# Gathers and scatters without a bounds check in a four-layer graph network (gather, segment sum, dense update)

## The chip, the cores and the metric

One NeuronCore of a Trainium2 chip (trn2) runs the whole program. The metric is the device time of one execution in microseconds, lower is better. The time before is the median of three runs. All times of the trace come from one further execution that was taken by the hardware profiler.

## The reference

The input is x, 50,000 nodes with 256 float32 features each, and 25,000 edges (src, dst, and one of 16 relation types). Four layers follow one another, each of the form

```python
x = layernorm(x + layer(x))
```

```python
# L0: mean over incoming edges, two dense products
out = relu(mean_aggregate(x, src -> dst) @ W_l.T + b_l + x @ W_r.T) + x
# L1: two relational convolutions; per relation r a mean over its edges, then a block-diagonal product
out = x @ root + bias + sum over r of blockdiag(W[r]) applied to mean over edges of type r
# L2: h = x @ W + b, mean of h over outgoing edges
# L3: a graph convolution with symmetric norm, relu, then a graph attention convolution, relu
```

Every layer needs two irregular accesses: a row of the node table for each edge, and for each node the sum over its edges.

## The kernel before

**Edges are sorted first.** Two lists of the 25,000 edges (padded to 25,600 = 128 partitions x 200), one ordered by dst and one by src, come from a radix sort of two passes (`sort_pass`, "lo" at digit 0 and "hi" at digit 1). Each pass handles 200 tiles of 128 edges in each list, 400 in all. For a tile the vector engine makes a one-hot of the digit, TensorE counts, the vector engine takes the rank (L533), ScalarE copies the record (L546) and the target index (L548), and GpSimd scatters 128 records of 16 B to the DRAM table by an indirect DMA (L610). The loop has eight slots, and a slot's buffers are free when its scatter has landed.

**Then six pairs of an edge pass and a node pass** (e0 and n0 to e5 and n5, called at L1430 to L1446; the attention weights are computed between n4 and e5).

`edge_pass` runs over 200 tiles of 128 edges with eight slots. GpSimd waits until the slot's message has been taken, then gathers 128 rows of the node table by an indirect DMA (L796); ScalarE multiplies them by the edge weight (L852); the vector engine adds each to the running sum of its segment (L898), and SyncE stores the sums to `seg`. e0 and e3 also turn and multiply each tile on TensorE (L948). e1 and e2 have the relation weights: TensorE spreads them, the vector engine multiplies (L877), and TensorE sums (L967), where for every second tile GpSimd first halves the product (`halve`, L805). After the last tile, one row per partition that a segment carries over is gathered, corrected and scattered back (L822, L827); there an index beyond the table marks a row that must be left alone.

`node_pass` runs over 65 batches of 768 nodes (six rows in each of 128 partitions) and one rest of 80 nodes. For each batch GpSimd waits until the buffer set is free (`batch_done`, four sets) and issues six indirect DMAs that gather each node's segment sum from `seg` (L1088); SyncE loads the node rows by plain DMAs (L1078). TensorE transposes (L1106) and multiplies (L1118), ScalarE copies the transposed rows out (L1131), and the vector engine combines (L1201 to L1215), takes the statistics (L1232, L1240) and raises `batch_done` (L1242). ScalarE normalises (L1144) and stores (L1155). n4 and n5 have one more step ahead of TensorE, `join` (L1180 to L1187), in which the vector engine adds the gathered sum to the node's own row; its order is written out by hand: join of batch n + 3, combine of batch n + 1, means of batch n. The rest batch gathers 80 rows with one DMA.

`attention` gathers two rows of `y3` for each edge tile, by source and by destination (L1345), and the vector engine takes three weighted sums of them.

**What sets the order around the change.** All indirect DMAs are issued by GpSimd, which writes their descriptors in software and in program order. A wait stands ahead of each gather of an edge pass and of each group of six in a node pass; in `sort_pass` there are two and an explicit no-op. Each indirect DMA takes one index per partition from a column of an index tile. The indices are bounded beforehand on the vector engine: the gather indices of the sorted lists by `min` with N - 1 when the records are made, the destination by `min` with N - 1 in `prepare`, the segment ends and the sort's targets by their arithmetic. Handed-over bounds are held in a register of GpSimd, which one MOVE on GpSimd's queue fills ahead of each DMA.

Of the kernel before, what the change touches and what calls it, by code (L numbers as in the profile page):

```python
# [24 lines left out]
P = 128  # L25
# [23 lines left out]
def gnn_kernel(nc, A, out):  # L49
    x_in = A["x"]  # L50
    N, D = x_in.shape
    E = A["src"].shape[0]
    T = -(-E // (P * SLOTS)) * SLOTS
    EP = P * T
# [14 lines left out]
    with ctx:  # L69
        def sb(name, shape, dt=F32, stack=ctx):  # L70
            return stack.enter_context(nc.sbuf_tensor(name, shape, dt))

        def counter(name):
            return Counter(ctx.enter_context(nc.semaphore(name)))
# [72 lines left out]
        gathered = [counter(f"gathered{k}") for k in range(SLOTS)]  # L147
        scattered = [counter(f"scattered{k}") for k in range(SLOTS)]
# [231 lines left out]
        def sort_pass(name, digit, targets):  # L380
# [16 lines left out]
            with ExitStack() as tmp:  # L397
# [8 lines left out]
                out_rec = sb(f"outrec_{name}", [P, SLOTS, 4], F32, tmp)  # L406
# [21 lines left out]
                @block.sync  # L428
                def _(sp):
                    if digit:  # L430
                        for j in range(LISTS):
                            for c in range(2):
                                sp.dma_start(stage[0:TH, j, c, :], sorted_lo[j][1:EP + 1, :].rearrange("(c q p) f -> c q (p f)", c=2, p=P)[c]).then_inc(load[0].sem, 16)
                    else:
                        sp.wait_ge(ready.sem, ready.at(1))
                        for i, src in enumerate(columns):
                            sp.dma_start(raw[0:FULLP, i, :], src[0:FULLP * T].rearrange("(p t) -> p t", t=T)).then_inc(load[0].sem, 16)
                            if RESTE:
                                sp.dma_start(raw[FULLP:FULLP + 1, i, 0:RESTE], src[FULLP * T:E].rearrange("(a t) -> a t", a=1)).then_inc(load[0].sem, 16)
                        sp.wait_ge(ends_ready.sem, ends_ready.at(1))  # L440
                        for j, e in enumerate((ends_d, ends_s)):
                            for h in range(2):
                                sp.dma_start(e[h * P * 256:(h + 1) * P * 256, :].rearrange("(p c) a -> p (c a)", p=P), end_row[:, 2 * j + h, :]).then_inc(cleared.sem, 16)
                        sp.wait_ge(cleared.sem, cleared.at(64))

                        for o, e in ((ed, ends_d), (es, ends_s)):
                            sp.dma_start(o.ends[:, 0:NBATCH * R].rearrange("p (n r) -> p n r", r=R),
                                         e[0:NBATCH * BATCH, :].rearrange("(n p r) a -> p n (r a)", p=P, r=R)).then_inc(cleared.sem, 16)
                            sp.dma_start(o.ends[0:REST, NT - 1:NT], e[NBATCH * BATCH:N, :]).then_inc(cleared.sem, 16)
                        sp.wait_ge(cleared.sem, cleared.at(64 + 64))  # L450
# [151 lines left out]
                @block.gpsimd  # L602
                def _(pool):
                    with pool.Fori(0, ROUNDS) as i:
                        for t, j in ORDER:
                            k = j * TURNS + t
                            pool.wait_ge(record_ready[k].sem, record_ready[k].at(i + 1))
                            pool.wait_ge(to_ready[k].sem, to_ready[k].at(i + 1))
                            pool.nop(nofuse=True)
                            pool.indirect_dma_start(  # L610
                                out=targets[j][:, :], out_offset=bass.IndirectOffsetOnAxis(ap=to[:, k:k + 1], axis=0),
                                in_=out_rec[:, k, :], in_offset=None, bounds_check=EP, oob_is_err=False).then_inc(scattered[k].sem, 16)
                    for k in range(SLOTS):
                        pool.wait_ge(scattered[k].sem, scattered[k].at(16 * ROUNDS))
                for k in range(SLOTS):
# [141 lines left out]
        def edge_pass(name, o, table, tw, seg, aw, weight, matrix=None, bias=None, rel=None, with_aux=False, without=None):  # L757
# [6 lines left out]
            with ExitStack() as tmp:  # L764
# [17 lines left out]
                def before_slot(c, k, i, n=BUFS):  # L782

                    q = c[(k - n) % SLOTS]
                    return q.sem, q.at(i + (k >= n))
# [5 lines left out]
                @block.gpsimd  # L791
                def _(pool):
                    def gather(n):
                        i, k = divmod(n, SLOTS)
                        pool.wait_ge(msg_ready[k].sem, msg_ready[k].at(i))
                        pool.indirect_dma_start(  # L796
                            out=rows[:, k, :], out_offset=None, in_=table[:, :],
                            in_offset=bass.IndirectOffsetOnAxis(ap=o.gather[:, n:n + 1], axis=0),
                            bounds_check=N - 1, oob_is_err=False).then_inc(gathered[k].sem, 16)

                    def halve(n):
                        i, k = divmod(n, SLOTS)
                        pool.wait_ge(prod_ready[k].sem, prod_ready[k].at(i + 1))
                        pool.wait_ge(*before_slot(product, k, i))
                        pool.tensor_tensor(pair[:, k // 2 % 2, :], prod[:, k % BUFS, 0:512], prod[:, k % BUFS, 512:1024], ALU.add).then_inc(pair_ready[k].sem, 1)  # L805

                    if rel is None:
                        for n in range(T):
                            gather(n)
                    else:  # L810
                        for n in range(SLOTS - 2):
                            gather(n)
                        for n in range(T):
                            if n + SLOTS - 2 < T:
                                gather(n + SLOTS - 2)
                            if n % 2 == 0:
                                halve(n)

                    for k in range(SLOTS):
                        pool.wait_ge(stored[k].sem, stored[k].at(16 * ITERS))  # L820
                    pool.wait_ge(ready.sem, ready.at(1))
                    pool.indirect_dma_start(  # L822
                        out=headrow[:, :], out_offset=None, in_=seg[:, :],
                        in_offset=bass.IndirectOffsetOnAxis(ap=o.head[:, 0:1], axis=0),
                        bounds_check=EP - 1, oob_is_err=False).then_inc(put_head.sem, 16)
                    pool.wait_ge(ready.sem, ready.at(2))
                    pool.indirect_dma_start(  # L827
                        out=seg[:, :], out_offset=bass.IndirectOffsetOnAxis(ap=o.head[:, 0:1], axis=0),
                        in_=headrow[:, :], in_offset=None, bounds_check=EP - 1, oob_is_err=False).then_inc(put_head.sem, 16)
                    pool.wait_ge(put_head.sem, put_head.at(32))  # L830
# [209 lines left out]
        def node_pass(name, o, ins, target, kind, matrix=None, bias=None):  # L1040
# [8 lines left out]
            with ExitStack() as tmp:  # L1049
# [31 lines left out]
                @block.gpsimd  # L1081
                def _(pool):
                    for n in range(NBATCH + 1):
                        i, s = divmod(n, BSLOTS)
                        pp, r = (P, R) if n < NBATCH else (REST, 1)
                        pool.wait_ge(batch_done[s].sem, batch_done[s].at(i))
                        for q in range(r):
                            pool.indirect_dma_start(  # L1088
                                out=inp[s][0][0:pp, q, :], out_offset=None, in_=ins[0][0][:, :],
                                in_offset=bass.IndirectOffsetOnAxis(ap=o.ends[0:pp, n * R + q:n * R + q + 1], axis=0),  # L1090
                                bounds_check=EP + P - 1, oob_is_err=False).then_inc(gathered[s].sem, 16)

                if matrix is not None:
                    @block.tensor
# [228 lines left out]
        def attention():  # L1323
# [3 lines left out]
            with ExitStack() as tmp:  # L1327
# [11 lines left out]
                @block.gpsimd  # L1339
                def _(pool):  # L1340
                    for n in range(T):
                        i, k = divmod(n, SLOTS)
                        pool.wait_ge(row_used[k].sem, row_used[k].at(i))
                        for j, idx in enumerate((ed.gather, ed.dst)):
                            pool.indirect_dma_start(  # L1345
                                out=rowa[:, k, j, :], out_offset=None, in_=y3[:, :],
                                in_offset=bass.IndirectOffsetOnAxis(ap=idx[:, n:n + 1], axis=0),
                                bounds_check=N - 1, oob_is_err=False).then_inc(gathered[k].sem, 16)

                @block.vector  # L1350
                def _(dve):
# [118 lines left out]
```

## Time and profile before

| what | value |
|---|---|
| median of 3 runs | 7535.57 us (7521.05 to 7540.85) |
| the profiled execution, its own time | 7533.57 us |
| its span, first to last instruction | 7531.7 us |
| mean granted TensorE clock | 0.772 |
| GpSimd busy | 5103.8 us, 4987 instructions |
| TensorE busy | 4628.4 us |
| vector engine busy | 4650.6 us |
| ScalarE busy | 2568.1 us |
| moved by DMA | 1412.19 MB, mean 188 GB/s |

How to read the rows: PE is TensorE's matmul side, PEld its weight load, DVE the vector engine, ACT ScalarE, POOL GpSimd. A name with a q (POOLq, DVEq) is that engine's instruction queue: register moves, waits and semaphore signals. A table of stretches gives start:end and length in microseconds, then for each engine the busy microseconds and the number of instructions, then TensorE's granted clock as a share of its full rate, the mean busy share of the 16 DMA engines, and GB/s. A group of instructions gives its count and the shortest, median and longest duration in nanoseconds. A wait gives the waiting group, its releaser, the total in microseconds, the number of times and the longest. "issue" is idle time in which an engine waited for nothing that the profile shows. The record of an indirect DMA on GpSimd covers the writing of its descriptors and not the transfer.

The stages lie in the span as follows, by the first and last gather or scatter of each: sort 268.7 to 1320.6, e0 to 1745.0, n0 1777.9 to 2297.0, e1 2321.9 to 2696.6, n1 to 3249.7, e2 3261.3 to 3635.9, n2 3666.4 to 4234.2, e3 4271.6 to 4537.2, n3 4568.4 to 5096.6, e4 to 5374.9, n4 5397.3 to 6001.2, attention 6026.3 to 6551.1, e5 to 6833.9, n5 6856.2 to 7492.2.

### The profile page before, as it was taken

To read this page: it belongs to the slowest core of one execution; us is meant where nothing else is said; L and a number is where in the kernel's file an instruction comes from. 1 tells how busy PE (TensorE), PEld (TensorE's weight loads), DVE (VectorE), ACT (ScalarE), POOL (GpSimd) and SP (SyncE) were. 2 spreads that over 40 slices of the span, in tenths; PEclk is the share of its full clock that TensorE was granted. 3 is DMA by queue.
4 is the path that set the end of the run, shared out by engine and by line. 5 is a ranking of instruction groups with operands and counts; after the bars stand their busy time and mean duration, and the time that the engine had idled before them with its cause. 6 is when DMAs were issued, how large, how long until landed. Compare 5 with 4: busy or idle time off the path is not lost. (4 is left out here: it accounts for less than half of the span.)

```text
span 7531.7 us, 110509 instructions
## 1 busy us (share of the span) xinstructions
PE 4628.4 (61%) x20832; PEld 3182.3 (42%) x20832; DVE 4650.6 (62%) x14519; ACT 2568.1 (34%) x6398; POOL 5103.8 (68%) x4987
## 2 busy tenths in 40 slices
PE   5655454398888988889899891000287700004998
PEld 1211111276775667766566671000166600003665
DVE  7655455776888855478677664553355544445776
ACT  0233222254553223332255553443233300033444
POOL 0477677176777877778766576776666577676664
PEclk9655555599999999999999995555598855557999
DMA  1000000166895468854699767886677733377997
GB/s 17 6 2 2 6 2 2 36 198 219 297 298 158 140 201 295 292 178 139 235 354 354 256 197 238 292 290 196 194 255 255 238 99 100 94 203 238 333 326 265
DMA packets 568753, 1412.19 MB, mean 188 GB/s; under 512 B 166037, under 2 KB 324434, under 8 KB 568642
## 3 DMA queue, kind: packets, MB, share of 16 engines
q0 software_dynamic: 215840, 524.84, 24.6%
q1 hardware_dynamic: 296066, 578.31, 23.2%
q10 hardware_dynamic: 56736, 308.03, 10.2%
q14 instruction: 97, 0.79, 0.0%
q8 instruction: 14, 0.23, 0.0%
HBM read 940.06 MB, written 470.69 MB: 187 GB/s over the span
## 5 line engine op out<-in xcount | busy, mean ns | idle before, releaser
L1088 POOL DMA_INDIRECT in_n<-seg_d,ends_d x1955 | 2017.2, 1032 | 884.7 <-issue 538.3
L1131 ACT COPY xT_n<-ps_n 128x512 f32<-128x512 f32 x975 | 509.1, 594 | 1739.5 <-PE ps_n L1106 1735.7
L1118 PE MATMUL ps_n<-w_g,xT_n 128*128 128x256 f32 x3128 | 866.3, 420 | 118.0 <-DVE u_n L1211 117.4
L1118 PE MATMUL ps_n<-w_root,xT_n 128*128 128x256 f32 x3128 | 827.9, 406 | 55.7 <-DVE u_n L1208 55.2
L1144 ACT ACTIVATE u_n<-u_n,scale_n 128x256 f32<-128x256 f32 x1564 | 796.4, 596 | 2.1 <-ACT u_n L1144 1.9
L1118 PEld LDWEIGHTS ps_n<-w_g,xT_n 128*128 128x128 f32 x3128 | 603.1, 205 | 253.4 <-issue 129.5
L978 PE MATMUL ps_e<-acc_e,carry_d 128*128 128x260 f32 x10 | 4.6, 547 | 1096.2 <-DVE acc_e L898 824.5
L1208 DVE TENSOR_TENSOR u_n<-ps_n,in_n 128x512 f32<-128x512 f32 x588 | 403.3, 686 | 424.0 <-DMA in_n<-seg_d,ends_d 273.4
L1118 PEld LDWEIGHTS ps_n<-w_root,xT_n 128*128 128x128 f32 x3128 | 579.0, 197 | 178.5 <-issue 60.3
L610 POOL DMA_INDIRECT sorted_lo<-outrec_lo,to_lo x400 | 391.4, 978 | 323.0 <-ACT to_lo L548 301.6
L1106 PE MATMUL ps_n<-ident,in_n 128*128 128x128 f32 x3910 | 487.1, 275 | 126.4 <-DVE in_n L1187 62.8
L852 ACT ACTIVATE msg_e<-rows_e,w_rel 128x256 f32<-128x256 f32 x600 | 304.7, 508 | 730.2 <-DMA rows_e<-y,gather_d 450.4
L1232 DVE BATCH_NORM_STATS2 stats_n<-u_n 128x6 f32<-128x256 f32 x1564 | 534.6, 411 | 0.1
L1106 PEld LDWEIGHTS ps_n<-ident,in_n 128*128 128x128 f32 x3910 | 452.9, 142 | 162.2 <-DVE in_n L1187 64.3
L877 DVE TENSOR_TENSOR prod_e<-ps_e,msg_e 128x512 f32<-128x512 f32 x800 | 513.6, 684 | 9.7 <-issue 3.8
L796 POOL DMA_INDIRECT rows_e<-x,gather_d x400 | 401.2, 1003 | 150.1 <-issue 93.6
L796 POOL DMA_INDIRECT rows_e<-y,gather_d x400 | 402.2, 1005 | 140.4 <-issue 71.5
L1088 POOL DMA_INDIRECT in_n<-seg_s,ends_s x391 | 409.2, 1046 | 129.4 <-issue 112.8
L898 DVE SCALAR_TENSOR_TENSOR acc_e<-acc_e,same_d,msg_e 128x256 f32<-128x256 f32 x600 | 289.9, 483 | 318.8 <-ACT msg_e L852 303.9
L978 PEld LDWEIGHTS ps_e<-acc_e,carry_d 128*128 128x128 f32 x10 | 1.9, 238 | 1098.2 <-DVE acc_e L898 826.0
L1118 PE MATMUL ps_n<-w_wr,xT_n 128*128 128x256 f32 x1564 | 373.6, 398 | 61.5 <-DVE u_n L1208 61.4
L967 PE MATMUL ps_e<-prod_e,ident 128*128 128x256 f32 x1600 | 380.8, 381 | 0.0
(349 smaller groups left out, 9624.9 us busy)
## 6 DMA issues: line engine op xcount, KB each, us to landing
in_n<-x SPq DMA_DIRECT2D x195, 768.0 KB
seg_d<-acc_e SPq DMA_DIRECT2D x800, 130.0 KB
in_n<-x SPq DMA_DIRECT2D x130, 780.0 KB
x<-u_n ACTq DMA_DIRECT2D x130, 768.0 KB
y<-u_n ACTq DMA_DIRECT2D x130, 768.0 KB
in_n<-y SPq DMA_DIRECT2D x130, 768.0 KB
x<-u_n ACTq DMA_DIRECT2D x65, 780.0 KB
in_n<-in_x_dram SPq DMA_DIRECT2D x65, 768.0 KB
```

What stands on the lines that cost most here:

```text
L610: pool.indirect_dma_start(out=targets[j][:, :], out_offset=bass.IndirectOffsetOnAxis(ap=to[:, k:k + 1], axis=0), in_=out_rec[:, k, :], in_ ...
L796: pool.indirect_dma_start(out=rows[:, k, :], out_offset=None, in_=table[:, :], in_offset=bass.IndirectOffsetOnAxis(ap=o.gather[:, n:n + 1] ...
L852: act.activation(msg[:, k, :], rows[:, k, 0:D], ACT.Copy, scale=w).then_inc(msg_ready[k].sem, 1)
L877: ins = dve.tensor_tensor(prod[:, k % BUFS, h * 512:(h + 1) * 512].rearrange("p (i b o) -> p i b o", i=2, o=4), rel_ps[:, 2 * (k % 2) + h, ...
L967: ins = pe.matmul(out_ps[:, k % BUFS, :], ident[:, :], src[:, j * D:(j + 1) * D], start=(j == 0), stop=(j == parts - 1))
L1088: pool.indirect_dma_start(out=inp[s][0][0:pp, q, :], out_offset=None, in_=ins[0][0][:, :], in_offset=bass.IndirectOffsetOnAxis(ap=o.ends[0 ...
L1106: last = pe.transpose(turn_ps[:, g, z:z + pp], inp[s][1][0:pp, 2 * g + q, c * P:(c + 1) * P], ident[0:pp, 0:pp])
L1118: last = pe.matmul(out_ps[0:pp, g, q * D:(q + 1) * D], xT[:, s % 2, g, z:z + pp], matrix[:, c, :], start=(bias is None and c == 0), stop=( ...
L1131: last = act.copy(xT[:, s % 2, g, 0:m * D], turn_ps[:, g, 0:m * D])
L1144: last = act.activation(u[s][0:pp, q, 0:D], u[s][0:pp, q, 0:D], ACT.Identity, bias=scale[0:pp, s, q, 1:2], scale=scale[0:pp, s, q, 0:1])
L1208: dve.tensor_tensor(us[0:pp, a:b, :], o_ps, ag[0:pp, a:b, 0:D], ALU.add).then_inc(row_ready[g].sem, 1)
L1232: last = dve.bn_stats(stats[0:pp, s % 2, q, :], us[0:pp, q, 0:D])
```

## The change

The four indirect DMAs at L610, L796, L1088 and L1345 are given no bound. With it goes the argument that an index out of range is no error, so that this one has its default. The two at L822 and L827, whose indices may lie beyond the table, keep both.

```diff
--- before.py
+++ after.py
@@ -609,7 +609,7 @@
                             pool.nop(nofuse=True)
                             pool.indirect_dma_start(
                                 out=targets[j][:, :], out_offset=bass.IndirectOffsetOnAxis(ap=to[:, k:k + 1], axis=0),
-                                in_=out_rec[:, k, :], in_offset=None, bounds_check=EP, oob_is_err=False).then_inc(scattered[k].sem, 16)
+                                in_=out_rec[:, k, :], in_offset=None, bounds_check=None).then_inc(scattered[k].sem, 16)
@@ -796,7 +796,7 @@
                         pool.indirect_dma_start(
                             out=rows[:, k, :], out_offset=None, in_=table[:, :],
                             in_offset=bass.IndirectOffsetOnAxis(ap=o.gather[:, n:n + 1], axis=0),
-                            bounds_check=N - 1, oob_is_err=False).then_inc(gathered[k].sem, 16)
+                            bounds_check=None).then_inc(gathered[k].sem, 16)
@@ -1088,7 +1088,7 @@
                             pool.indirect_dma_start(
                                 out=inp[s][0][0:pp, q, :], out_offset=None, in_=ins[0][0][:, :],
                                 in_offset=bass.IndirectOffsetOnAxis(ap=o.ends[0:pp, n * R + q:n * R + q + 1], axis=0),
-                                bounds_check=EP + P - 1, oob_is_err=False).then_inc(gathered[s].sem, 16)
+                                bounds_check=None).then_inc(gathered[s].sem, 16)
@@ -1345,7 +1345,7 @@
                             pool.indirect_dma_start(
                                 out=rowa[:, k, j, :], out_offset=None, in_=y3[:, :],
                                 in_offset=bass.IndirectOffsetOnAxis(ap=idx[:, n:n + 1], axis=0),
-                                bounds_check=N - 1, oob_is_err=False).then_inc(gathered[k].sem, 16)
+                                bounds_check=None).then_inc(gathered[k].sem, 16)
```

## Rows read from the trace of the kernel before

**Rows 1.** The page's list of engines: busy time, share of the span, instructions.
```profile
PE 4628.4 (61%) x20832; PEld 3182.3 (42%) x20832; DVE 4650.6 (62%) x14519; ACT 2568.1 (34%) x6398; POOL 5103.8 (68%) x4987
```

**Rows 2.** Table of stretches: sort, e0, n0, e1, n2, n3, n5.
```profile
268.70:1320.60 1051.90, 535.40 (x1611) 164.71 (x1610) 548.33 (x2399) 286.99 (x1644) 782.61 (x800) 0.50 0.04 3
1478.50:1745.00 266.50, 244.93 (x1159) 185.69 (x1160) 202.85 (x779) 149.44 (x390) 205.81 (x200) 0.98 0.67 193
1777.90:2297.00 519.10, 454.50 (x2329) 393.08 (x2330) 434.05 (x1332) 297.34 (x631) 400.15 (x391) 0.95 0.88 292
2321.90:2696.60 374.70, 361.81 (x1548) 252.02 (x1547) 325.95 (x586) 100.91 (x199) 325.75 (x297) 0.98 0.47 138
...
3666.40:4234.20 567.80, 561.11 (x2633) 376.05 (x2634) 418.50 (x1238) 286.39 (x610) 401.06 (x391) 0.99 0.99 352
4568.40:5096.60 528.20, 0.00 (x0) 0.00 (x0) 301.47 (x1150) 209.89 (x440) 409.18 (x391) 0.50 0.83 288
...
6856.20:7492.20 636.00, 579.56 (x2628) 383.74 (x2628) 464.19 (x1569) 287.80 (x611) 404.31 (x391) 0.95 0.91 318
```

**Rows 3.** Timeline of GpSimd in the sort: start us, us, instruction, idle before it.
```profile
299.60 0.98 POOL L610 DMA_INDIRECT sorted_lo<-outrec_lo,to_lo  x1 [0.30 <-ACT to_lo L548]
300.88 0.98 POOL L610 DMA_INDIRECT sorted_lo<-outrec_lo,to_lo  x1 [0.30 <-ACT to_lo L548]
```

**Rows 4.** Waits of GpSimd at L1088: whole span, then n2, n4 and n5.
```profile
POOL in_n L1088 <- issue: 651.2, 2131, 0.7
...
POOL in_n L1088 <- DVEq L1242: 61.0, 48, 3.5
...
POOL in_n L1088 <- DVEq L1242: 88.1, 36, 5.1
...
POOL in_n L1088 <- DVEq L1242: 129.9, 56, 6.4
```

**Rows 5.** Timeline of GpSimd in e1: one cycle of halving and two gathers.
```profile
2398.91 1.28 POOL L805 TENSOR_TENSOR pair_e<-prod_e 128x512 f32<-128x512 f32 x1
2400.35 1.01 POOL L796 DMA_INDIRECT rows_e<-x,gather_d  x1 [0.16 <-issue]
2401.67 1.00 POOL L796 DMA_INDIRECT rows_e<-x,gather_d  x1 [0.30 <-PE ps_e L967]
```

**Rows 6.** Chain of waits in n5, one turn: start us, us, what.
```profile
7305.62 0.19 DVE mv_n L1240 x2
...
7305.84 0.03 POOLq L1088
...
7306.38 0.03 POOLq L1088
...
7306.60 0.35 POOL in_n L1088
...
7313.32 4.01 DMA in_n<-seg_d,ends_d
...
7324.09 0.19 DVE mv_n L1240 x2
```

**Rows 7.** Instructions by line: count, duration ns min/median/max, first and last start.
```profile
L610 POOL DMA_INDIRECT sorted_lo<-outrec_lo,to_lo x400: 977/978/1077, 268.7 to 780.7; - x134
...
L796 POOLq MOVE  x1200: 29/29/29, 1477.7 to 6827.1; - x172
...
L1088 POOLq MOVE  x2346: 29/29/29, 1777.2 to 7490.4; - x196
...
L1088 POOL DMA_INDIRECT in_n<-seg_s,ends_s x391: 961/998/1518, 4568.4 to 5095.6; - x196
...
L1345 POOLq MOVE  x400: 29/29/29, 6025.6 to 6534.1; - x134
```

**Rows 8.** Timeline around the only plain DMAs of GpSimd, L344.
```profile
62.47 0.06 DVE L338 MEMSET edge_key<- 1x4 f32 x1 [0.56 <-PEq L181]
...
62.93 4.37 POOL L344 DMA_DIRECT2D first_round<-edge_key  x8 [57.16 <-DVEq L332]
```

## The prediction

> **What bounds the kernel now.** I read the page's list of engines first [rows 1]: no engine is busy for more than 68% of the span, so the whole span names no bound. The stages do. A table of stretches, one for each stage [rows 2], shows GpSimd at 0.74 to 0.78 wherever it only gathers or scatters and waits for nobody, whatever the others do (n1 reads like n0, e2 like e1, and e3 to e5 and the attention gathers like e0). What fills the other quarter is seen in the timeline of GpSimd [rows 3]: in the sort an indirect DMA takes 0.98 us, then come 0.30 us of nothing, then the next, and the period is 1.28 us, some 800 times over; in an edge pass it is 1.00 and 0.30 [rows 5]. The list of waits calls that 0.30 us "issue", and it is no wait for data [rows 4]: 2131 times at L1088, each at most 0.7 us, 0.31 on average. So GpSimd's descriptor work, 0.98 to 1.01 us of record and 0.30 us behind it, sets the pace of nearly all stages: both sorts, the six edge passes, the attention gathers, n0, n1 and n3. In e1 and e2 the cycle is two gathers and one halving of 1.28 us, 3.78 us together [rows 5].
>
> Three node passes have another partner. In n2, TensorE is busy 561 of 568 us and the DMA engines 0.99 [rows 2], and GpSimd waited 48 times for the vector engine. In n4 and n5 it waited 36 and 56 times [rows 4]. The chain of waits of n5 [rows 6] shows the loop: the vector engine ends a batch at 7305.8, GpSimd issues six gathers for the buffer set freed (7306.6 to 7313.0), the last lands 4 us later, join and combine follow, and the next batch of the same parity is freed at 7324.3. That is 18.5 us for two batches, so of the twelve gathers of two batches six lie on the chain.
>
> **What the change removes.** 4746 indirect DMAs lose the bound: 800 (L610), 1200 (L796), 2346 (L1088), 400 (L1345) [rows 7]. The twelve head-row DMAs of L822 and L827 keep it. Nothing is added or moved, and no wait changes. Bytes, rows and destinations stay, so the DMA engines' work is the same.
>
> Term 1, the register move. A bound is handed over in a register: a MOVE of 29 ns stands before each DMA, 1200 at L796 and 2346 at L1088 [rows 7]. GpSimd's queue runs them while the engine still works on earlier DMAs; in steady state they cost nothing, and what hides them is the 1.3 us of descriptor work per DMA. Two such moves, with the handling of the DMA between them, are 0.54 us apart in the chain of n5 (7305.84 and 7306.38) [rows 6], under half of 1.3 us, so the cover holds.
>
> Term 2, the start after a real wait. A wait ahead of a gather now sits on the MOVE, and the gather's record begins 0.76 us after it: 0.03 for the move, 0.51 for handling the DMA, 0.2 more (from 7305.84 to 7306.60) [rows 6]. Without a MOVE the wait sits on the DMA itself. The one DMA of GpSimd that carries its own wait is the first of L344: its releaser, the memset of L338, ends at 62.53 and it starts at 62.93, so 0.40 us after [rows 8]. If a gather behaves so, 0.36 us come off each turn of the loops of n5 and n4: 32 turns x 0.36 = 12 us in n5, and at most as much in n4; n2 gives nothing, its DMA engines are full. Ends: 0 and 24 us. I take 10, under the middle, since L344 is not indirect.
>
> The Trainium skill, page "Perfetto Trace Analysis", section "DMA Instruction — SWDGE (GPSIMD)", has the instruction decoded and pushed ahead of its semaphore wait; by that the full 24 us would come, and the sum would be 14 us lower.
>
> Term 3, the work inside the DMA. This decides, and no row shows an indirect DMA without a bound. Bound from above: the last gather of a node pass has 80 rows and takes 961 ns where those of 128 rows take 998 [rows 7], so 48 rows cost 37 ns, 0.77 ns each, and all that scales with rows is 128 x 0.77 = 99 ns. A comparison made per row lies inside those 99 ns, with reading the index, scaling it, and writing two descriptors: some five like steps, 20 ns for one. The same size is seen between two forms of the instruction: a scatter of 16 B rows 978 ns, a gather of 1 KB rows 998 [rows 7]. The far ends: 0, if the same code runs with the largest bound, and 0.30 us, the whole silence, which plain DMAs don't have (eight in 4.37 us, one right behind the other [rows 8]). I take 20 ns, by the two rows that are nearest, and 5 to 85 ns as the case's own ends. That the silence goes as well I hold unlikely: behind a halving, when the queue had 1.28 us to prepare, it is still 0.16 us [rows 5], so it belongs to the engine and not to the register.
>
> How many of them count: all of the sorts (800), edge passes (1200), attention (400) and n0, n1, n3 (3 x 391 = 1173), 3573 in all; in n4 and n5 half, 65 batches x 3 = 195 each; none in n2. That is 3963. What is late next: in e1 and e2 TensorE, busy 361.8 of 374.7 us, so 12.9 us for 200 gathers or 65 ns each; in n0 and n1 the DMA engines at 0.88, 12% of 1.33 us or 160 ns. At 20 ns neither is reached. 3963 x 0.020 = 79 us.
>
> Sum: 79 + 10 = 89 us off the profiled execution's 7533.6 us, 7444.6. The median of the runs is 2.0 us above that execution, so 7446 us.
>
> **Rivals.** *The check is not dropped, only its limit.* The instruction may be carried out by the same code with the table's own size as its bound. For: 0.77 ns per row is so little that a comparison may be free in it. Against: the register and its MOVE go for certain. Then only term 2 is left, 0 to 24 us: 7510 to 7534, say 7524. Chance 0.31.
>
> *Transfers set the pace.* In n0 and n1 the DMA engines are at 0.88, in n3 0.83, in n5 0.91 [rows 2], and batches wait for landings; if the landing of each gather stays where it is, GpSimd gets ahead in vain. Against: in n0, n1 and n3 it waits for no free buffer (nearly all its idle time there is the 0.30 us), so the buffers are empty for want of gathers. It would leave sorts, edge passes and attention, 2400 x 20 ns = 48 us: 7486. Chance 0.05. The Trainium skill, page "DMA: Bandwidth & Descriptors", section "Issuing engines are not separate DMA queues", calls the time to initiate a DMA usually small beside the DMA itself; by that rule even those 48 us would not come, against the 0.04 DMA share of the sort, where issue is plainly the larger.
>
> *The large gain.* The code with a bound is a slow path with a branch per row or a report at the end; over 85 ns go, at the far end the 0.30 us. At 85 ns the saving is 3963 x 0.085 + 17 = 354 us, 7180. At 0.30 us it would be 1189, but TensorE stops e1 and e2 at 13 us each instead of 60, e0 and e3 at 21 instead of 60 (busy 244.9 of 266.5), and the DMA engines n0 and n1 at 62 instead of 117 [rows 2], 282 back, so some 6630. Chance 0.06.
>
> *Slower.* The diff drops `oob_is_err=False` as well, so the DMA falls back to the default, under which an index out of range is an error. If that form makes the engine look over all indices or report after the last descriptor, each of 4746 DMAs gets longer, at the same 3963 places. It decides from 23 us / 3963 = 6 ns on. At 20 ns, as long as the gain I forecast, it gives 7533.6 + 79 + 2 = 7615. For: nothing in the trace shows that form. Against: it needs a report that today's form, which must skip rows, does without. Chance 0.08.
>
> **How the numbers follow.** The forecast (5 to 85 ns saved, likeliest 20) has 0.50. What a measurement of this kernel can tell from no change is about 0.3%, 23 us, which 6 ns per DMA already make. Faster: 0.50 + 0.05 + 0.06 = 0.61; same 0.31; slower 0.08. The range reaches down to 85 ns, 7180, and up past no change to 7550, 4 ns lost per DMA; outside lie the large gain and nearly all of the slower case, some 0.14.
>
> **What would show it.** GpSimd's MOVE records at L610, L796, L1088 and L1345 gone, 4746 of them. The median of L1088 at 978 instead of 998 ns and the period of the sort at 1.263 instead of 1.283 us with the silence still 0.30 us would confirm term 3; e1's cycle of 3.78 us shorter by 0.04. In n5 the first gather 0.40 instead of 0.79 us after the vector engine's last instruction of the batch would confirm term 2. n2 stays at 568 us. A median of 998 ns makes the first rival right; a silence under 0.30 us or a median under 915 ns, the large gain; a median above 1004 ns, the slower case; shorter records with n0, n1 and n3 as long as before, the transfers.

## The result, and the profile of the changed kernel

The changed kernel takes 7328.2 us (median of four runs, 7325.2 to 7340.1) beside 7538.2 us of the kernel before: ratio 0.973, with the interval 0.971 to 0.975. Forecast were 7446 us, a gain of 89 us; the gain is 210 us. The sign and the range held, and the size is missed by more than a factor of two.

The instructions by line [rows 7], now without a single MOVE at L610, L796, L1088 and L1345:

```profile
L610 POOL DMA_INDIRECT sorted_lo<-outrec_lo,to_lo x400: 954/958/1060, 271.7 to 775.7; - x134
...
L796 POOL DMA_INDIRECT rows_e<-in_x_dram,gather_d x200: 942/947/1211, 1465.2 to 1723.5; - x100
...
L1088 POOL DMA_INDIRECT in_n<-seg_s,ends_s x391: 905/946/1480, 4477.4 to 4978.3; - x196
...
L1345 POOL DMA_INDIRECT rowa<-y,gather_d x200: 942/1004/1177, 5867.3 to 6378.7; - x100
L1345 POOL DMA_INDIRECT rowa<-y,dst_idx x200: 942/946/958, 5868.5 to 6380.0; - x100
```

The middle number is the median in ns. A scatter of the sort went from 978 to 958 ns, a gather from 998 to 946. The reader should also see two odd ones: the shortest gather of L1088, the one with 80 rows, went from 961 to 905, so it saved no less than those with 128 rows; and one of the two groups of the attention stage has its median at 1004 (before it was 1000, and 998 in the other).

The table of stretches, same stages as [rows 2] (start:end and length; busy us of PE, PEld, DVE, ACT, POOL; clock, DMA share, GB/s): sort, e0, n0, e1, n2, n3, n5.

```profile
271.80:1307.70 1035.90, 517.55 (x1611) 167.58 (x1610) 529.17 (x2399) 286.89 (x1644) 766.41 (x800) 0.50 0.04 3
1465.30:1724.50 259.20, 241.92 (x1160) 186.03 (x1161) 202.23 (x779) 149.93 (x390) 198.49 (x200) 0.97 0.68 199
1757.40:2256.10 498.70, 443.66 (x2342) 385.02 (x2342) 434.48 (x1334) 297.45 (x631) 379.84 (x391) 0.98 0.91 304
2280.80:2644.30 363.50, 356.21 (x1548) 251.97 (x1547) 322.06 (x586) 100.91 (x199) 315.15 (x298) 0.98 0.50 142
3583.00:4151.30 568.30, 561.65 (x2634) 376.19 (x2635) 418.52 (x1238) 286.49 (x610) 377.75 (x391) 0.99 0.99 353
4477.40:4979.20 501.80, 0.00 (x0) 0.00 (x0) 301.90 (x1150) 209.59 (x440) 382.97 (x391) 0.50 0.88 303
6677.30:7287.70 610.40, 570.40 (x2635) 379.40 (x2636) 462.61 (x1565) 287.94 (x611) 380.52 (x391) 0.97 0.95 331
```

Stage lengths before and after, from the start of the first gather or scatter to the end of the last, in both profiled executions:

| stages | DMAs | before | after | saved | ns per DMA |
|---|---|---|---|---|---|
| sort, both passes | 800 | 1025.9 | 1009.8 | 16.1 | 20 |
| e0, e3, e4, e5 | 800 | 1053.7 | 1022.5 | 31.2 | 39 |
| e1, e2 | 400 | 749.3 | 727.0 | 22.3 | 56 |
| n0, n1, n3 | 1173 | 1569.8 | 1502.8 | 67.0 | 57 |
| n2 | 391 | 567.9 | 568.3 | -0.4 | 0 |
| n4 | 391 | 603.9 | 570.4 | 33.5 | 86 |
| attention | 400 | 524.8 | 513.7 | 11.1 | 28 |
| n5 | 391 | 636.0 | 610.4 | 25.6 | 65 |

The table of stretches for n4, before and after:

```profile
5397.30:6001.20 603.90, 473.81 (x2261) 405.39 (x2262) 306.74 (x756) 182.77 (x250) 407.87 (x391) 0.88 0.75 250
5272.60:5843.10 570.50, 463.11 (x2258) 398.63 (x2259) 308.32 (x760) 182.92 (x250) 377.76 (x391) 0.89 0.79 266
```

(The 26 us between the two passes of the sort are left out.) Together 206.4 us, which is all but 1.6 us of the difference of the two spans (7531.7 and 7323.7). So nothing was lost or won between the stages. The column on the right is what asks for reasons: why 52 ns for a gather and 20 for a scatter, why do the attention gathers give only 28, and why does n4 give 86, more than a gather has lost? One limit of this table: it holds one execution of each kernel. In six executions whose n4 and n5 have the same code (this one and those of experiments 6 to 10), n4 took 562.5 to 570.4 us and n5 606.7 to 610.4, so a difference of a few us in one stage says little.

Last, the chain of waits in n5, where the vector engine ends a batch and GpSimd starts on its buffers [rows 6] (start us, us, what):

```profile
7105.55 0.19 DVE mv_n L1240 x2
7105.74 0.26 issue
7106.00 0.95 POOL in_n L1088
7106.95 0.30 issue
```

The first gather now starts 0.26 us after the vector engine's last instruction; before it was 0.79 us (7305.81 to 7306.60). The silence between two gathers is 0.30 us as before.

### The profile page after: what moved, and what is told of

It is laid out like the page before. It is cut to its first block and busy times, and to the rows that moved or that the text cites. A ratio compares the mean times of both kernels' runs of the same rounds, so it can differ in the third digit from the quotient of the medians.

```text
span 7323.7 us, 105763 instructions
## 1 busy us (share of the span) xinstructions
PE 4540.3 (62%) x20832; PEld 3153.5 (43%) x20832; DVE 4620.6 (63%) x14519; ACT 2568.8 (35%) x6398; POOL 4881.0 (67%) x4987
## 3 DMA queue, kind: packets, MB, share of 16 engines
q0 software_dynamic: 215840, 524.84, 25.6%
## 5 line engine op out<-in xcount | busy, mean ns | idle before, releaser
L1088 POOL DMA_INDIRECT in_n<-seg_d,ends_d x1955 | 1899.9, 972 | 902.5 <-issue 559.9
L1118 PE MATMUL ps_n<-w_g,xT_n 128*128 128x256 f32 x3128 | 845.9, 413 | 94.0 <-DVE u_n L1211 93.6
L610 POOL DMA_INDIRECT sorted_lo<-outrec_lo,to_lo x400 | 383.2, 958 | 323.2 <-ACT to_lo L548 287.8
L796 POOL DMA_INDIRECT rows_e<-x,gather_d x400 | 383.3, 958 | 149.5 <-issue 81.7
L796 POOL DMA_INDIRECT rows_e<-y,gather_d x400 | 382.7, 957 | 140.2 <-issue 81.7
L1088 POOL DMA_INDIRECT in_n<-seg_s,ends_s x391 | 383.0, 980 | 129.2 <-issue 118.8
```

The lines of the kernel that those rows point to most:

```text
L610: pool.indirect_dma_start(out=targets[j][:, :], out_offset=bass.IndirectOffsetOnAxis(ap=to[:, k:k + 1], axis=0), in_=out_rec[:, k, :], in_ ...
L796: pool.indirect_dma_start(out=rows[:, k, :], out_offset=None, in_=table[:, :], in_offset=bass.IndirectOffsetOnAxis(ap=o.gather[:, n:n + 1] ...
L1088: pool.indirect_dma_start(out=inp[s][0][0:pp, q, :], out_offset=None, in_=ins[0][0][:, :], in_offset=bass.IndirectOffsetOnAxis(ap=o.ends[0 ...
L1118: last = pe.matmul(out_ps[0:pp, g, q * D:(q + 1) * D], xT[:, s % 2, g, z:z + pp], matrix[:, c, :], start=(bias is None and c == 0), stop=( ...
```

## The experiments

**1. Each form of the DMA by itself.** A program of its own in which GpSimd issues 24 DMAs of each form while all else is still:

```python
for turn in range(3):
    for k in range(SLOTS):
        pool.indirect_dma_start(out=ga_bound[0:128, k, :], out_offset=None, in_=x_in[:, :],
            in_offset=bass.IndirectOffsetOnAxis(ap=idx[0:128, k:k + 1], axis=0), bounds_check=N - 1, oob_is_err=False).then_inc(done, 16)
    pool.wait_ge(done, ...)
```

> Nothing of the network is computed here: GpSimd alone issues 24 indirect DMAs of each form, eight at a time, and the records are read. Forms: gather of 1 KB rows, gather of 16 B rows, scatter of 1 KB rows, scatter of 16 B rows, each with a bound and without; gathers of 1 KB rows and scatters with 64 or 16 rows instead of 128; a bound with the default that an index out of range is an error; no bound with that default off; a bound held in a register that is filled once. Per-row theory (the prediction's): the saving grows with the rows, 52 ns at 128 rows, 26 at 64, 6 or 7 at 16. Fixed theory: 52 ns at 128, 64 and 16 rows. Direction theory: gathers save 52 ns and scatters 20 whatever the row's size. Size theory: 1 KB rows save 52 and 16 B rows 20 whatever the direction. Code theory (the work inside the DMA): the held register is as slow as today's bound, 998 ns. Register theory: the held register saves most of it, under 960 ns. The default for an index out of range: 0 to 5 ns by the code theory, the whole difference by the error-mode theory.

Instructions by line (shortest, median and longest in ns). "ga" to "ge" are gathers of 1 KB rows, "gf" and "gg" of 16 B rows, "sa" and "sb" scatters of 1 KB rows, "sc" and "sd" of 16 B rows, "ha" and "hb" gathers with 64 rows; then gathers (L126 with the bound, L131 without) and scatters (L136, L141) with 16 rows. Two more forms, gathers of 1040 B rows, have medians of 998 and 946 like those of 1 KB.

```profile
L61 POOL DMA_INDIRECT ga_bound<-in_x_dram,idx x24: 992/998/1077, 23.4 to 58.0; - x24
L66 POOL DMA_INDIRECT gb_none<-in_x_dram,idx x24: 942/946/959, 61.0 to 93.2; - x24
L71 POOL DMA_INDIRECT gc_bound_err<-in_x_dram,idx x24: 1007/1012/1022, 96.7 to 131.5; - x24
L76 POOL DMA_INDIRECT gd_none_noerr<-in_x_dram,idx x24: 940/946/967, 134.5 to 168.4; - x24
L81 POOL DMA_INDIRECT ge_reg<-in_x_dram,idx x24: 992/998/1006, 171.4 to 204.9; - x24
L86 POOL DMA_INDIRECT gf_small_bound<-small,idx x24: 992/997/999, 208.4 to 241.8; - x24
L91 POOL DMA_INDIRECT gg_small_none<-small,idx x24: 940/944/957, 244.4 to 275.7; - x24
L96 POOL DMA_INDIRECT sa_bound<-src,idx x24: 982/984/1022, 278.7 to 312.2; - x24
L101 POOL DMA_INDIRECT sb_none<-src,idx x24: 965/971/980, 314.9 to 350.0; - x24
L106 POOL DMA_INDIRECT sc_small_bound<-src,idx x24: 980/982/998, 353.1 to 386.2; - x24
L111 POOL DMA_INDIRECT sd_small_none<-src,idx x24: 965/969/972, 388.6 to 420.1; - x24
L116 POOL DMA_INDIRECT ha_half_bound<-in_x_dram,idx x24: 941/947/988, 423.0 to 455.9; - x24
L121 POOL DMA_INDIRECT hb_half_none<-in_x_dram,idx x24: 903/908/928, 458.7 to 489.7; - x24
L126 POOL DMA_INDIRECT ia_few_bound<-in_x_dram,idx x24: 884/890/922, 493.0 to 527.2; - x24
L131 POOL DMA_INDIRECT ib_few_none<-in_x_dram,idx x24: 841/847/857, 529.7 to 558.9; - x24
L136 POOL DMA_INDIRECT ta_few_bound<-src,idx x24: 842/846/895, 561.8 to 591.6; - x24
L141 POOL DMA_INDIRECT tb_few_none<-src,idx x24: 840/842/862, 593.9 to 622.5; - x24
```

Read in pairs. A gather saves 52 ns with 128 rows (998, 946), 39 with 64 (947, 908), 43 with 16 (890, 847), and 53 with rows of 16 B. Most of the cost of its bound is fixed: with an eighth of the rows 43 of the 52 ns are left. The per-row theory, on which the prediction stood, wanted 26 and 7, and falls. A scatter saves 13 ns whether its rows have 1 KB (984, 971) or 16 B (982, 969), and 4 with 16 rows: at 128 rows the direction decides, and not the size. For the scatter, unlike the gather, the saving falls with the number of rows. In the network the scatter saved 20 ns (978, 958); why it is 13 here stays open. The held register costs as much as today's bound (998). The default under which an index out of range is an error makes a bounded gather 14 ns slower (1012) and changes nothing for an unbounded one (946 and 946). What takes the 40 ns that a gather pays and a scatter does not, no run shows.

**2. The bound kept, in a register that is filled once.**

```diff
                 def _(pool):
+                    bound = pool.to_reg(EP + P - 1)
                     for n in range(NBATCH + 1):
...
-                                bounds_check=EP + P - 1, oob_is_err=False).then_inc(gathered[s].sem, 16)
+                                bounds_check=bound, oob_is_err=False).then_inc(gathered[s].sem, 16)
```

and the same at the other three places.

> The kernel before, each bound kept but held in a register that GpSimd fills once per stage, so that 4746 MOVEs go and the bounds stay. Code theory (two terms: work inside the DMA, and the start after a real wait): median of gathers still 998 ns and of scatters 978, sorts, edge passes, n0, n1, n3 and attention as before within 2 us each, but n4 and n5 shorter by some 15 to 20 us each, since the wait sits on the DMA: 7500 us. Register theory (the MOVE or the register costs the time): gathers 946 ns, 7330 us.

7487.6 us beside 7541.2 of the kernel before on the same chip, ratio 0.993 (0.991 to 0.996). The gathers stay at 998 ns and the sort at its period; n4 goes from 603.9 to 577.7 us and n5 from 636.0 to 615.0. These 47 us are the whole gain: the spans of the two profiled executions differ by 45. Instructions by line of this kernel, where L1092 is the former L1088, median 998 ns:

```profile
L1092 POOL DMA_INDIRECT in_n<-seg_d,ends_d x1955: 950/998/1505, 1782.7 to 7448.0; - x196
```

Its table of stretches, n4 and n5:

```profile
5399.30:5977.00 577.70, 454.67 (x2258) 391.78 (x2259) 305.80 (x756) 182.76 (x250) 404.02 (x391) 0.91 0.79 263
6834.00:7449.00 615.00, 572.42 (x2628) 380.27 (x2629) 462.21 (x1564) 286.83 (x610) 405.55 (x391) 0.97 0.94 328
```

And its chain of waits in n5, with the first gather 0.26 us behind the batch's end:

```profile
7112.35 0.19 DVE mv_n L1244 x2
7112.55 0.26 issue
7112.80 1.00 POOL in_n L1092
```

So the register theory falls, and the start after a real wait is a term of its own. Without a MOVE between them, the wait sits on the gather, and what GpSimd's queue does with a DMA ahead of its start (some 0.5 us) is done while it waits. In n4 TensorE's granted clock rose as well, from 0.88 to 0.91, and its busy time fell from 474 to 455 us; how much of the 26 us comes by way of that, no run separates.

**3. The wait taken off the gather again, in the changed kernel.**

```diff
                         pool.wait_ge(batch_done[s].sem, batch_done[s].at(i))
+                        pool.nop(nofuse=True)
                         for q in range(r):
```

> The changed kernel with a no-op between the wait for a free buffer set and the six gathers of each batch, so that the wait sits on the no-op and not on the first gather. If the start after a real wait is a term of its own: n4 and n5 some 15 us longer each, first gather 0.7 to 0.8 us after the vector engine's last instruction of the batch, the rest unchanged, 7360 us. If it is not: 7330 us and the first gather still 0.26 us after it.

7360.1 us beside 7541.2, ratio 0.977 (0.975 to 0.979), where the changed kernel has 0.973; the medians, taken on two chips, are 32 us apart. The chain in n5:

```profile
7055.07 0.19 DVE mv_n L1241 x2
7055.26 0.02 issue
7055.28 0.02 POOLq L1087
7055.30 0.72 issue
7056.02 0.94 POOL in_n L1089
```

The 0.76 us are back. n4 takes 574.8 us and n5 620.5. That is 15 us more than in the profiled execution of the changed kernel, and 14 to 26 more than in the six executions with the same n4 and n5, where experiment 2 gave 47. Of the rest of the difference between the two profiled executions (30 us in all), 10 lie in the stretches between the stages, which the no-op does not touch, and 5 are spread over the other stages.

Now n4 and n5 can be compared in all four combinations. The two stages together take

| | bound kept | bound dropped |
|---|---|---|
| start 0.76 to 0.79 us behind the wait | 1239.9 | 1195.3 |
| start 0.26 us behind the wait | 1192.7 | 1180.8 (1169.4 to 1180.8) |

Either step alone gives 45 to 47 us; the second, on top of the first, gives 12 to 26. The mechanism is shown from both sides, and its worth is not one number.

**4. The bounds kept, an index out of range an error.**

```diff
-                                bounds_check=EP + P - 1, oob_is_err=False).then_inc(gathered[s].sem, 16)
+                                bounds_check=EP + P - 1, oob_is_err=True).then_inc(gathered[s].sem, 16)
```

and the same at the other three places.

> The kernel before with all bounds kept, but an index out of range now an error (the default) at the four places of the change. Error-mode theory (that default, and not the missing bound, makes the DMA shorter): gathers 946 ns, about 7350 us. Code theory, that the comparison itself costs: gathers within 10 ns of 998, within 40 us of 7538. Slower rival of the prediction: a report costs time, gathers above 1004 ns, over 7560 us.

7572.4 us beside 7541.2, ratio 1.0047 (1.0031 to 1.0063). Gathers take 1012 ns, 14 more, and scatters 972, 6 less. This is the slower case of the prediction, and it exists, but only where a bound stands beside that default; an unbounded DMA does not pay it.

**5 and 6. The change at one place alone.** In the one kernel the bound goes at L610 only, in the other at L1088 only; the edit is the diff's own hunk.

> The kernel before with the bound dropped at L610 alone, the 800 scatters of the sort. Fixed cost by direction: 20 ns each, 16 us, 7522 us, all other stages as before. If something shared by all indirect DMAs of the program is what changed: gathers shorter too, well under 7500 us.

7510.1 us beside 7528.5, ratio 0.9980 (0.9966 to 0.9994): 18 us between the medians, 15 by the ratio, and in the trace 8.2 and 8.1 us in the two passes, with 958 ns a scatter.

> The kernel before with the bound dropped at L1088 alone, 2346 gathers of the node passes. Additive theory: n0, n1, n3 20 to 26 us shorter each, n4 and n5 25 to 34, n2 unchanged, 126 us in all, 7412 us; edge passes and sorts as before. If the stages share a limit, the sum of this run and of the others' shares does not reach the 208 us of the whole change.

7402.3 us, ratio 0.983 (0.981 to 0.986), 126 us below the same runs of before. n0, n1 and n3 are 21.0, 21.3 and 25.7 us shorter, n4 34.2, n5 29.1, n2 1.2 longer. The gathers of the edge passes keep medians of 998 to 1008 ns and the scatters 978. The shares add up: 16 for the sort, 126 for the node passes, and 65 for the edge passes and the attention in the table above make 207.

**7. The attention stage without most of its vector work.**

```diff
-                                ins = dve.scalar_tensor_tensor(junk[:, k, h, :], rowa[:, k, j, :], 1.0, v[:, :], ALU.mult, ALU.mult,
+                                ins = dve.scalar_tensor_tensor(junk[:, k, h, 0:8], rowa[:, k, j, 0:8], 1.0, v[:, 0:8], ALU.mult, ALU.mult,
```

> The changed kernel with the three weighted sums of the attention stage taken over 8 columns instead of 256 (the other 248 are left out), so that the vector engine is all but idle there. In the changed kernel the stage gained 11 us for 400 gathers where 52 ns each make 21. If gathers that start while such a sum runs wait for its end: median and maximum both near 946 ns, stage 400 x 1.251 = 501 us instead of 514. If the lengthening has another source (DMA landings, queues): 514 us and a median of the gather_d group still at 1004 ns.

The stage takes 499.7 us, and no gather is longer than 958 ns:

```profile
L1345 POOL DMA_INDIRECT rowa<-y,gather_d x200: 942/946/958, 5865.1 to 6362.7; - x100
```

So the vector engine's sums lengthen the gathers. How is seen in the timeline of the changed kernel, at two tiles of that stage:

```profile
6000.66 0.42 DVE L1356 SCALAR_TENSOR_TENSOR att_junk<-rowa,vb 128x256 bf16<-128x256 f32 x1
6000.83 1.07 POOL L1345 DMA_INDIRECT rowa<-y,gather_d  x1 [0.30 <-issue]
...
6003.15 0.42 DVE L1356 SCALAR_TENSOR_TENSOR att_junk<-rowa,vb 128x256 bf16<-128x256 f32 x1
6003.46 0.95 POOL L1345 DMA_INDIRECT rowa<-y,gather_d  x1 [0.30 <-issue]
```

A gather that starts with 0.25 us of the sum still to run takes 1.07 us; one that starts 0.11 us before the sum's end takes 0.95. The whole stage shows the same: in the changed kernel none of the 48 gathers that start with under 0.12 us of a sum left is longer than 962 ns, and the 106 that start with 0.18 us or more left take 998 to 1177. Before the change about as many gathers started during a sum (192 of 400, now 196), but only 29 of them with 0.18 us or more left. So their mean was 1008 ns (403.1 us for 400) above a shortest of 994, and is now 980 (392.1 us) above 942.

The other stages show the pattern too. In n3 of the changed kernel, where three sums follow one another, each with both inputs in SBUF:

```profile
4736.89 1.89 DVE L1217 TENSOR_TENSOR u_n<-in_n 128x512 f32<-128x512 f32 x3
4737.52 1.48 POOL L1088 DMA_INDIRECT in_n<-seg_s,ends_s  x1 [0.30 <-issue]
```

In e0, e3, e4 and e5, 113 of 800 gathers were more than 20 ns above the median before the change and 175 after it, and all but two of the 175 overlap a sum with both inputs in SBUF. What the long gathers took above the median rose from 12.6 to 23.1 us there and from 3.8 to 13.6 us in the attention stage, and fell from 17.9 to 8.0 us in n4. In n4 and n5 no gather that had L1211 or L1215 running beside it just after its start (0.125 us), instructions whose first operand lies in PSUM, took over 1007 ns before or over 958 after. No run changed those instructions, so outside the attention stage this is read from the traces and not tested.

**8. n2 with a quarter less to transfer.**

```diff
-        node_pass("n2", ed, ((seg_d, DW), (y1, D), (x1, D)), x2, "rgcn2", matrix=mats["root2"], bias=bias3["bias2"])
+        node_pass("n2", ed, ((seg_d, DW), (y1, D)), x2, "rgcn2", matrix=mats["root2"], bias=bias3["bias2"])
```

A second line, in `combine`, adds y1 in the place of the missing x1, so that the vector engine's work stays.

> The changed kernel with n2's load of x1 left out (y1 is added in its place), a quarter of the bytes that n2 moves. n2 took 568 us before and after. If the DMA engines bound it: about 500 us, as n0 and n1. If TensorE bounds it (busy 561 us): 560 to 568 us, and GpSimd's waits for the vector engine stay.

The stage in the table of stretches of this kernel:

```profile
3578.20:4146.20 568.00, 563.38 (x2631) 377.40 (x2631) 427.75 (x1239) 285.96 (x610) 377.65 (x391) 0.99 0.79 263
```

568.0 us at a DMA share of 0.79 instead of 0.99: the DMA engines do not bound n2. TensorE does, as far as its busy time tells, 563 of the 568 us. The prediction had n2 right for a wrong reason.

**9 and 10. A version that beats both.** Experiment 7 asks for sums that do not hold the gathers up. The two attention vectors are copied to PSUM once:

```diff
+                ps_v = tmp.enter_context(nc.psum_tensor("ps_v", [P, 2, 512], F32))
...
+                    link(dve, dve.tensor_copy(ps_v[:, 0, 0:D], va[:, :]))
+                    link(dve, dve.tensor_copy(ps_v[:, 1, 0:D], vb[:, :]))
...
-                            for h, (j, v) in enumerate(((0, va), (1, va), (1, vb))):
-                                ins = dve.scalar_tensor_tensor(junk[:, k, h, :], rowa[:, k, j, :], 1.0, v[:, :], ALU.mult, ALU.mult,
+                            for h, (j, v) in enumerate(((0, 0), (1, 0), (1, 1))):
+                                ins = dve.scalar_tensor_tensor(junk[:, k, h, :], rowa[:, k, j, :], 1.0, ps_v[:, v, 0:D], ALU.mult, ALU.mult,
```

> The changed kernel once more, as the partner of the next one on the same chip: 0.973 of the kernel before.

> The changed kernel with the two attention vectors copied to PSUM once, so that each of the three weighted sums of a tile reads one operand from SBUF and one from PSUM instead of two from SBUF; nothing is left out. If a gather is held up by a running sum because both its operands come from SBUF: gathers of the stage at 946 ns, stage 500 us instead of 514, the whole kernel 14 us (0.2%) faster than the changed one. If any running sum holds a gather up, whatever its operands: stage 514 us, no gain, or a little longer if the reading of PSUM is slower.

On one chip, five runs each: 7329.8 us for the changed kernel and 7314.4 for this one, 0.972 (0.9705 to 0.9737) and 0.970 (0.9684 to 0.9715) of the kernel before. The intervals overlap, but the five runs of the one (7310.1 to 7319.9) all lie below the five of the other (7323.3 to 7334.3), and the stage is where the gain is (514.2 us in the one, 499.7 in the other). Instructions by line of this version:

```profile
L1346 POOL DMA_INDIRECT rowa<-y,gather_d x200: 942/946/962, 5876.6 to 6374.1; - x100
```

And the stage in its table of stretches:

```profile
5876.60:6376.30 499.70, 0.00 (x0) 0.00 (x0) 221.12 (x1192) 0.58 (x1) 378.15 (x400) 0.50 0.37 105
```

The vector engine is busy for 221 us as before (223). The gathers still start while a sum runs, 189 of them with 0.18 us or more left, and none is longer than 962 ns. The Trainium skill, page "SBUF — State Buffer", section "Who interferes with whom", says that a vector instruction with two SBUF inputs contends with a GpSimd instruction that reads SBUF, since its second input comes through the shared read interface; these two kernels agree, 1004 against 946 ns for one group of gathers, if the gather counts as such a reader by its indices (`gather_d` in its record). The same section infers that a tensor_tensor does not hold up a DMA whose descriptors GpSimd writes, since that writing needs the write interface; here the measurement decides, by the gather of 1.48 us beside L1217. Whether it is the reading of the indices that waits, no run separates.

## Why the prediction was right in sign and wrong in size

**What bounds the kernel.** Right. Every stage said to go at GpSimd's pace became shorter, with the 0.30 us of silence before a gather unchanged.

**Term 3, the work inside the DMA: this step failed, in its size.** It read: all that scales with the rows is 99 ns, a comparison made per row lies inside, and of five like steps one is 20 ns. The cost of a gather's bound hardly scales with the rows (52, 39 and 43 ns at 128, 64 and 16), so the 99 ns bounded nothing. A gather gives 52 ns against the 20 of the sum. The scatter's 20 ns hit the forecast by luck: the argument was the same wrong one, and that scatter and gather differ was not foreseen. On the 3573 DMAs said to count in full the forecast was 71 us; at 20 ns for 800 scatters and 52 for 2773 gathers it would have been 160, and 148 were measured. e0, e3, e4, e5 and the attention gave 20 us less than their count (39 and 28 ns a gather), and n0, n1, n3, e1 and e2 gave 8 more. Gathers that start under a sum of the vector engine took 20 us more above the median than before in the first five, which is just what is missing. For the attention stage that cause is shown by 7 and 10; for the others it is read from the traces.

**The count in n4 and n5: this step failed too.** Half, 195 each, gave 8 us at 20 ns and would give 20 at 52; measured were 59. Half is not what the runs show. With the start left as late as it was (3 against before) the 782 gathers without a bound gave 45 us, 57 ns each, so nearly every one of them counted and not every second. GpSimd's own records became 54 us shorter in the two stages, of which 52 ns for each gather make 41. The other 13 came from the gathers that were held up: n4's had a mean of 1043 ns and became shorter by 77 and not by 52.

**Term 2, the start after a real wait.** The mechanism was right, and its price too small: 0.53 us and not 0.36, chiefly since the indirect DMA starts sooner behind its wait than the plain one at L344 (0.26 against 0.40 us). I took 10 us of the 0 to 24. With the bounds kept it was worth 47 us (2), on top of their removal 12 to 26 (3). So terms 2 and 3 are not to be added in these two stages, as the prediction did. Why either alone brings nearly as much as both stays open; TensorE's granted clock differs between these kernels too (in n4 0.88 before, 0.91 in 2, 0.88 in 3 and 0.89 with the change; in n5 0.95 before and 0.97 in the others), and its matmuls lie on the chain of n5. The Trainium skill's page "Perfetto Trace Analysis", section "DMA Instruction — SWDGE (GPSIMD)", by which the instruction is decoded ahead of its semaphore wait, agrees with the trace: 0.26 us from the releaser's end to the start.

**Term 1, the MOVE.** Right: with a held register the gathers in full stages are no faster.

**n2.** 0 us as forecast, but not for the DMA engines, which the prediction named in its term 2 (8).

**The rivals.** The same code with the largest bound: out, 52 ns are gone. Transfers: out, n0, n1 and n3 gave their gathers' share in full. The large gain: the 0.30 us of silence stayed, and 52 ns are short of its 85. Slower: that default costs a gather 14 ns where a bound stands beside it (4), and nothing where none does (1).

## What to carry to other kernels

Where GpSimd is 75% busy with indirect DMAs and the rest is 0.30 us of silence before each, its descriptor work is the pace, and 52 ns off each gather and 20 off each scatter, with the earlier start, are 2.7% of the kernel; price such a change from a measured DMA of either form and not from a cost per row, as 0.89 of the 1.00 us is there with 16 rows. Do not add two gains that lie in one loop. If the bounds must stay, hold them in a register that is filled once: no MOVE then stands between a wait and its DMA, and 0.7% come without giving the check up. And look at what the vector engine reads while GpSimd writes descriptors.

## What the runs showed of the hardware

- With 128 rows a bound costs a gather 52 ns of 998 and a scatter 13 to 20 of about 980, with rows of 16 B as with 1 KB; with 16 rows it costs 43 and 4. As an error instead of a skip it costs a gather 14 more and a scatter 6 less (978, 972).
- GpSimd's record of a gather without a bound takes 847 ns with 16 rows, 908 with 64 and 946 with 128.
- A wait carried by the indirect DMA itself lets it start 0.26 us behind the releaser's end; carried by a MOVE or a no-op in front of it, 0.76 to 0.79.
- A vector instruction with both operands in SBUF that still runs when a gather starts lengthens it, the more the longer it still runs: up to 1.18 us for 0.95 in the attention stage, and 1.48 beside L1217 in n3. With one operand in PSUM it does not (962 ns at most).
